# Two windowed attentions: pass-one and pass-two score matmuls on the two halves of TensorE's rows

### What is the reference?

```python
# attention of block L0: 8 sequences, both sides of the window
attn = jnp.einsum('bhqd,bhkd->bhqk', q, k) * HEAD_DIM ** -0.5
band = jnp.abs(idx[:, None] - idx[None, :]) <= 128
attn = jax.nn.softmax(jnp.where(band, attn, -jnp.inf), axis=-1)
out  = jnp.einsum('bhqk,bhkd->bhqd', attn, v)      # heads side by side, then @ Wo.T

# attention of block L1 (_swa), causal: block of 128 queries r against the 256 keys s of its own and the block before
scores = jnp.einsum('bhnre,bhnse->bhnrs', qb, kc) / np.sqrt(E)
band = (s >= r + 1) & (s <= r + W)                  # W = 128
attn = jax.nn.softmax(jnp.where(band, scores, -1e30), axis=-1)
out  = jnp.einsum('bhnrs,bhnse->bhnre', attn, vc)
```

### What does the change do?

- Queries and keys of a head, and under them the three rows of the maximum, now lie on 51 rows of one half of TensorE's rows (from 0 or from 64), with no zeroed half. The two memsets of `q_rows` and `k_rows` before the loads are gone.
- `both_passes` sets each pass-two matmul, on one half, beside a pass-one matmul on the other half.
- In query blocks with keys before them ("skewed"), pass one runs as four matmuls of 32 queries, each on 32 of TensorE's columns with its own stretch of keys: 288 keys (both sides) or 160 (causal). One mask matmul on the two 32-wide edges follows. DVE's maximum reads the same 288 or 160 columns.
- The matmuls that turn the maxima for the next group (`AT_MAX`) come after unit 2 of 8 (both sides) or 1 of 4 (causal) instead of after unit 0.
- In the attention of L0 the split of the maxima moves from DVE to Pool.
- All loops over the sequences are unrolled, on every engine.
- Each stage begins with 16 matmuls on constants, ahead of the wait for the loads.
- 24 small copies on Pool build the two edge masks with the other constants.

```diff
+                for name, first, last, heads in (("edge_both", "col_ge", "col_le", 1), ("edge_causal", "col_gt", "col_le", 2)):
+                    for r in range(0, P, 32):
+                        own = slice(r, r + 32)
+                        for m in range(heads):
+                            step(pool.tensor_copy(C[name][own, m, 0, :], C[first][own, 0, own]))
+                            step(pool.tensor_copy(C[name][own, m, 1, :], C[last][own, 0, own]))
...
-    MAX_ROW = 64 + ROWS
+    MAX_ROW = ROWS
+    BOTH = (0, 64)
...
-    AT_MAX, AT_SUMS = 0, (4 if RU == 2 else 2)
+    AT_MAX, AT_SUMS = (2, 4) if RU == 2 else (1, 2)
+    WARM = 16
+    REACH = 160 if causal else 288
...
+        skewed = (False, True, True, True)     # causal
+        skewed = (False, True, True, False)    # both sides
...
-                for g in range(2):
-                    copy_values(0, g)
-                group(0, 0)
-                with pool.Fori(0, nb - 1) as b:
+                if not causal:
+                    split(pool, 0)
...
+                        select(q, n)
+                        if n == 0 and q + 1 < NQ and not causal:
+                            split(pool, q + 1)
...
-                    for m, (hh, prl) in enumerate(heads):
-                        pe.matmul(bank[:, m * W:m * W + (k1 - k0) * P], qs[0:MAX_ROW, g, 0, prl, i * P:(i + 1) * P],
-                                  ks[0:MAX_ROW, g, hh, prl, k0 * P:k1 * P], start=(m == 0), stop=False,
-                                  skip_group_check=True)
+                    for j in parts:
+                        if skewed[i]:
+                            for c in range(0, P, 32):
+                                pe.matmul(bank[c:c + 32, j * W:j * W + REACH],
+                                          qs[rows, g, prls[j], i * P + c:i * P + c + 32],
+                                          ks[rows, g, prls[j], i * P + c - P:i * P + c - P + REACH],
+                                          start=(j == 0), stop=False, skip_group_check=True,
+                                          tile_position=(BOTH[hh], c))
+                        else:
+                            pe.matmul(bank[:, j * W:j * W + (k1 - k0) * P], qs[rows, g, prls[j], i * P:(i + 1) * P],
+                                      ks[rows, g, prls[j], k0 * P:k1 * P], start=(j == 0), stop=False,
+                                      skip_group_check=True)
+                    if skewed[i]:
+                        o = bank.rearrange("p (m x s) -> p m x s", m=per1, x=2)[:, :, :, 0:32]
+                        mm = pe.matmul(o, C["ident_bf"][:, :], edge[:, :, :, :], start=False, stop=False,
+                                       skip_group_check=True)
...
-                       ks[0:MAX_ROW + 6, g, hh, prl, k * P:(k + 1) * P],
-                       qs[0:MAX_ROW + 6, g, 0, prl, i0 * P:i0 * P + w], start=(m == 0), stop=False,
+                    rows = slice(BOTH[hh], BOTH[hh] + ROWS + 3)
+                        mm = pe.matmul(ps[:, 3 + v % 3, j * W:j * W + w], ks[rows, g, prls[j], k * P:(k + 1) * P],
+                                       qs[rows, g, prls[j], i0 * P:i0 * P + w], start=(j == 0), stop=False,
...
+                def both_passes(q, n, r):
+                    for j in range(per1):
+                        pass2(q, n, r, (j,))
+                        if q + 2 < NQ:
+                            pass1(q + 2, n, r, (j,))
...
+                for _ in range(WARM):
+                    pe.matmul(turn, C["ident_bf"][:, :], C["col_ge"][:, :, :].rearrange("p k c -> p (k c)"),
+                              start=True, stop=True)
...
-                dve.memset(ks[:, 2:4, :, :, :], 0.0).then_inc(s_ones, 1)
-                dve.memset(qs[:, :, :, :, :], 0.0).then_inc(s_ones, 1)
...
+                    w = REACH if skewed[i] else len(keys[i]) * P
```

More of the change, by code:

```diff
@@ L1276, in load, with max_rows @@
                         for hh in range(2):
[L1277 to L1281, removed]
+                            src = stack[b, 8 * hh + 2 * g:8 * hh + 2 * g + 2, :, :]
+                            sp.dma_start(dst[BOTH[hh]:BOTH[hh] + ROWS, g, :, :],
+                                         src.rearrange("h r n -> r h n")).then_inc(s_load[g], 16)
+                def max_rows(q):
                     sp.wait_ge(s_nrow, q + 1)
@@ L1285, in max_rows @@
                         hh, prl = hl // 2, hl % 2
[L1286 to L1299, removed]
+                        sp.dma_start(qs[BOTH[hh] + MAX_ROW:BOTH[hh] + MAX_ROW + 3, q % 4, prl, :],
+                                     nrow[3 * hl:3 * hl + 3, q % 2, :]).then_inc(s_mrow, 16)
+                    sp.wait_ge(s_mrow, q * 64 + 64)
                 for g in range(4):
                     load(0, g)
+                sp.wait_ge(s_ones, 1)
                 for hh in range(2):
[L1304 to L1310, removed]
+                    sp.dma_start(ks[BOTH[hh] + MAX_ROW:BOTH[hh] + MAX_ROW + 3, :, :, :].rearrange("r g p n -> r (g p n)"),
+                                 ones[:, :]).then_inc(s_one_rows, 16)
+                max_rows(0)
+                for q in range(NQ):
+                    if q + 1 < NQ:
+                        max_rows(q + 1)
+                    if q + 4 < NQ:
+                        sp.wait_ge(s_p2, (q + 1) * U2 * 2)
+                        load(q // 4 + 1, q % 4)
             @block.gpsimd
@@ new lines, in _ @@
+                if not causal:
+                    split(pool, 0)
+                pool.wait_ge(s_vz, 1)
+                for q in range(2):
+                    copy_values(q)
+                for q in range(NQ):
+                    if q + 2 < NQ:
+                        if q >= 2:
+                            pool.wait_ge(s_pv, (q - 1) * 4)
+                        copy_values(q + 2)
+                    for n in range(U2):
+                        select(q, n)
+                        if n == 0 and q + 1 < NQ and not causal:
+                            split(pool, q + 1)
@@ L1391, in pass2 @@
[L1391 to L1394, removed]
[L1395 to L1400 removed]
+                turn_free = None
@@ new lines, in take_turn, with pass1 @@
+                def take_turn(sem, value):
+                    nonlocal turn_free
+                    if turn_free:
+                        pe.wait_ge(*turn_free)
+                    turn_free = (sem, value)
+                def pass1(q, m, r, parts):
+                    i, prls = pairs1[m]
+                    g, u, hh = q % 4, q * U1 + 2 * m + r, 1 - r
+                    rows = slice(BOTH[hh], BOTH[hh] + ROWS)
+                    bank = ps[:, u % 3, :]
+                    k0, k1 = keys[i][0][0], keys[i][-1][0] + 1
+                    if 0 in parts:
+                        if m == 0 and r == 0:
+                            pe.wait_ge(s_load[g], (q // 4 + 1) * 64)
+                        if u >= 3:
+                            pe.wait_ge(s_max, u - 2)
+                    for j in parts:
[10 more added lines that the diff above has]
+                                      skip_group_check=True)
+                    if parts[-1] < per1 - 1:
+                        return
+                    if skewed[i]:
+                        o = bank.rearrange("p (m x s) -> p m x s", m=per1, x=2)[:, :, :, 0:32]
+                        mm = pe.matmul(o, C["ident_bf"][:, :], edge[:, :, :, :], start=False, stop=False,
+                                       skip_group_check=True)
+                    else:
+                        for k, mask in keys[i]:
+                            if mask:
+                                o = bank.rearrange("p (m w) -> p m w", w=W)[:, :, (k - k0) * P:(k - k0 + 1) * P]
+                                mm = pe.matmul(o, C["ident_bf"][:, :], C[mask][:, 0:per1, :], start=False,
+                                               stop=False, skip_group_check=True)
+                    mm.then_inc(s_p1, 1)
@@ L1451, in project_out @@
                     mm.then_inc(s_y, 1)
-                def group(b, g, first=False, last=False):
-                    q = b * 4 + g
+                for _ in range(WARM):
+                    pe.matmul(turn, C["ident_bf"][:, :], C["col_ge"][:, :, :].rearrange("p k c -> p (k c)"),
+                              start=True, stop=True)
+                for q in range(2):
+                    for m in range(U1 // 2):
+                        for r in range(2):
+                            pass1(q, m, r, range(per1))
+                    if q == 0:
+                        turn_max(0)
+                for q in range(NQ):
+                    b, g = divmod(q, 4)
                     for n in range(U2):
-                        pass2(q, g, n, 0)
-                        if not (last and g >= 2):
-                            pass1(b + (1 if g >= 2 else 0), q + 2, (g + 2) % 4, 2 * n)
+                        both_passes(q, n, 0)
                         if (n - LAG + 1) % RU == 0:
@@ L1479, in group @@
```

(134 more changed lines are left out.)

202 lines of the change are left out of this document (74 added, 128 removed).

### What does the profiler show before the change?

How to read it: one execution, slowest core, us unless ns; L and a number is a source line. 1 busy time by engine, 2 the same in 40 slices (tenths; PEclk the granted TensorE clock), 3 DMA queues, 4 the chain that set the end, 5 groups by cost and what they waited for, 6 DMA issues and landing times. The chain is left out here.

```text
span 2152.9 us, 42219 instructions
## 1 busy us (share of the span) xinstructions
PE 1550.3 (72%) x11456; PEld 917.3 (43%) x11472; DVE 1149.8 (53%) x3365; ACT 873.4 (41%) x1849; POOL 894.5 (42%) x1434
## 2 busy tenths in 40 slices
PE   3964899999787227876167999988598796029774
PEld 1332455555333014544034666644365463025543
DVE  5555777777546691110646777737587404771110
ACT  2534566666544142111153666646254232043110
POOL 3532344444244036877014555530244010047775
PEclk9977999999898658888588999977799898559887
DMA  1007011111002002333262111105332002003333
GB/s 50 0 5 264 25 38 38 38 42 33 1 10 66 13 1 67 60 60 45 55 234 54 46 45 51 47 2 183 99 115 73 10 0 79 0 28 63 60 60 65
DMA packets 131099, 119.73 MB, mean 56 GB/s; under 512 B 16499, under 2 KB 118264, under 8 KB 130986
## 3 DMA queue, kind: packets, MB, share of 16 engines
q1 hardware_dynamic: 108490, 102.00, 15.2%
q0 software_dynamic: 22528, 16.79, 5.8%
HBM read 63.31 MB, written 56.62 MB: 56 GB/s over the span
## 5 line engine op out<-in xcount | busy, mean ns | idle before, releaser
L1575 DVE TENSOR_REDUCE attw_minus_max<-attw_banks 128x1 f32<-128x384 f32 (+1 forms) x512 | 222.3, 485 | 68.6 <-PE attw_banks L1387 62.3
L1540 ACT ACTIVATE attw_weights<-attw_banks 128x384 f32<-128x384 f32 (+1 forms) x512 | 196.1, 435 | 92.3 <-PE attw_banks L1403 92.1
L1347 POOL TENSOR_SCALAR_AFFINE_SELECT attw_weights<-attw_weights 128x256 f32<-128x256 f32 x384 | 149.8, 406 | 191.0 <-ACT attw_weights L1540 190.3
L1575 DVE TENSOR_REDUCE two_minus_max<-two_banks 128x2 f32<-128x512 f32 (+1 forms) x256 | 154.7, 622 | 80.4 <-PE two_banks L1387 72.2
L1347 POOL TENSOR_SCALAR_AFFINE_SELECT two_weights<-two_weights 128x512 f32<-128x512 f32 x224 | 137.3, 634 | 140.0 <-ACT two_weights L1540 140.0
L1381 PE MATMUL attw_banks<-attw_k_rows,attw_q_rows 112*128 112x384 bf16 (+1 forms) x512 | 156.4, 306 | 37.4 <-DMA attw_k_rows<-k_stack 32.1
L1540 ACT ACTIVATE two_weights<-two_banks 128x512 f32<-128x512 f32 (+1 forms) x256 | 138.2, 541 | 88.1 <-PE two_banks L1403 87.2
L1403 PE MATMUL attw_banks<-attw_q_rows,attw_k_rows 118*128 118x384 bf16 (+1 forms) x512 | 154.2, 305 | 7.5 <-DMA attw_q_rows<-attw_max_rows 4.5
L1381 PE MATMUL two_banks<-two_k_rows,two_q_rows 112*128 112x256 bf16 (+1 forms) x512 | 93.3, 264 | 24.9 <-DMA two_k_rows<-k_stack 23.6
L846 POOL DMA_INDIRECT acc_rows<-ffn1m_y,ffn1m_ids_added x64 | 100.3, 1567 | 21.9 <-issue 19.4
L846 POOL DMA_INDIRECT acc_rows<-ffn0m_y,ffn0m_ids_added x64 | 100.0, 1562 | 22.0 <-issue 19.1
(11 more groups left out here) (532 smaller groups left out, 3693.7 us busy)
## 6 DMA issues: line engine op xcount, KB each, us to landing
two_q_rows<-q_stack SPq DMA_DIRECT2D x128, 96.0 KB, 2.2
two_k_rows<-k_stack SPq DMA_DIRECT2D x128, 96.0 KB, 2.3
attw_q_rows<-q_stack SPq DMA_DIRECT2D x64, 96.0 KB, 2.2
attw_k_rows<-k_stack SPq DMA_DIRECT2D x64, 96.0 KB, 2.2
q_stack<-two_parts SPq DMA_DIRECT2D x16, 384.0 KB, 2.6
k_stack<-two_parts SPq DMA_DIRECT2D x16, 384.0 KB, 3.0
acc_rows<-all_x SPq DMA_DIRECT2D x2, 2048.0 KB, 9.3
ffn0m_w<-in_F SPq DMA_DIRECT2D x16, 256.0 KB, 3.1
```

What stands on the lines that cost most here:

```text
L1347: ins = pool.affine_select(out=o, in_=o, compare_op=ALU.is_ge, fill=0.0, base=base, pattern=[[0, per2], [over_q, P]], channel_multiplier=o ...
L1540: act.activation(pt[:, (g * U2 + n) % NB, hh * per1 * w:(hh + 1) * per1 * w] .rearrange("p (h w) -> p h w", w=w), src, ACT.Exp, scale=SCAL ...
L1575: dve.tensor_reduce(nmax[:, g % 2, i, at:at + per1], ps[:, (g * U1 + n) % 3, :].rearrange("p (m w) -> p m w", w=W)[:, :, 0:w], AXX, ALU.ma ...
```

### How long did it take before?

| | |
|---|---|
| time, median of 3 (lowest, highest) | 2156.47 us (2155.01, 2170.05) |
| span of the profiled execution | 2152.9 us |
| PE busy, whole span | 1550.3 us (72%) |
| DVE, ACT, POOL busy, whole span | 1149.8, 873.4, 894.5 us |
| steady part of `attw` (229 to 563 us): PE, DVE, ACT, POOL busy | 322.29, 252.11, 227.60, 161.22 of 334 us |
| steady part of `two` (1154 to 1425 us): PE, DVE, ACT, POOL busy | 256.31, 183.38, 169.26, 147.26 of 271 us |

### What was predicted before the run?

The prediction took TensorE to bound both attentions, with the later maxima chain as a new limit. Gains of 55 us in `attw`, 19 us in `two` and 12 us at stage starts summed to 86 us: 2070 us, range 2025 to 2115.

### What happened to the run time?

The kernel now needs 17.7% more time.

The changed kernel takes 2540.56 us (2537.92 to 2547.23, four runs) against 2159.86 us for the kernel before in the same comparison: ratio 1.1765, 95% interval 1.1728 to 1.1802. It is slower by 380.7 us.

A forecast was written before the change was run, and what follows sets the result against it.

The forecast's parts named there:

- TensorE bounds both attentions: Steady parts of `attw` and `two`: TensorE busy 322.3 of 334 us and 256.3 of 271 at granted clock 0.99.
- A skewed unit of pass one costs 0.12 + 0.03 instead of 0.27 us: Pass one of both attentions: four 32-column tiles run side by side, saving 1.0 us a group in `attw`, 1.4 in `two`.
- some tenths of a microsecond a group: Both attentions: cost put on switches between tiled and full matmuls, from 0.15 instead of 0.06 us before the first tiled matmul.
- the 1.0 us that I had counted as gained: First attention, `attw`: saving per group expected from running pass one of skewed units as 32-column tiles.
- If the halves overlap, 1 us more goes: Both attentions: if matmuls on the two row halves overlap, pass one hides behind pass two, saving 1 us more.
- The clock: Both attentions: durations were taken at TensorE's granted clock of 0.99, with a falling clock only in the way to slower.
- The way to the other side that I named: Both stages: no overlap, switches drain the array, late maxima idle TensorE, clock falls; 2175 us; slower by over 1%: 0.03.
- The later maxima set a floor of 8.4 and 8.0 us a group: Chain turning the maxima to rows, started later: bounds a group at 8.4 us in `attw`, 8.0 in the causal stage.
- my 3.0 + 5.0: Causal group: 5.0 us for the maxima chain, starting after half a group, added to 3.0 for a floor of 8.0 us.
- my rows: Profile rows of the kernel before: turning the maxima to their rows landing, 1250.59 to 1254.47, plus about 1 us landing.
- the 7.9 us a group that I forecast: Causal stage `two`: expected group time, against 8.5 us before, gaining 0.6 x 32 = 19 us.
- The memsets and the warm start give 6 us a stage: Start of each stage: dropping memsets ahead of the loads and starting warm saves about 6 us a stage, 12 us.

### Why was the prediction wrong?

I forecast 2070 us, faster by 4%; the kernel took 2540.56 us against 2159.86, slower by 17.6%.

**The main cause.** The changed kernel runs both attentions mostly at TensorE's lower clock, 1.2 GHz: granted clock 0.57 and 0.50 in the two steady parts, 0.99 before. With only the rest of the change (unrolled loops, later maxima, split on Pool) the steady parts took 320 and 272 us at a clock of 1.00; with the whole change 547 and 458. At full clock a group of the changed kernel costs 11.57 us in the first attention (seen in two of its short stretches at 1.00), which would be 370 us for the stage. For the causal one an estimate is 297 us: the 419 us of the run with nine added matmuls a unit, less these matmuls. So of the 413 us by which the two stages grew over those with only the rest of the change, the clock took about 177 + 161 = 338 us and the changes of array shape about 50 + 25 = 75 us, by these estimates. What shows the clock as the cause: adding four matmuls on zeros to each unit (nine in the causal attention) raised the granted clock to 0.98 and 0.99, and the kernel went from 2540.56 to 2461.4 us while doing 4,352 matmuls more. The Trainium skill, "TensorE: Matmul & The Clock Gate", Part 1, says that "the default state is throttled, and activity releases the throttle"; the runs agree, with 0.57 and 0.50 before the added matmuls and 0.98 and 0.99 with them, and they add that TensorE was busy in 456.52 of 458 us by the profile while granted only 0.50.

**What brought the clock down.** A unit (a pass-two matmul, two in the causal attention, with the pass-one matmuls and masks beside it) alternates between array shapes: a half of the rows by 128 columns, a half by 32 columns, and the full array for the mask. Each change of shape leaves about 0.1 us with nothing streaming, at either clock. A skewed unit (one whose pass one is cut into 32-column tiles) streams 0.31 us out of 0.64 at full clock; before, it streamed nearly all of 0.45. Neither half of the change brings the clock down to stay: it needed both. With half rows and no tiles the stages ran at 0.88 and 0.95 (at 0.50 first, for 83 us in the first attention, and then at 1.00), with the tiles on the full rows at 1.00 and 0.97. In the causal stage the tiles on full rows stream the same columns as the changed kernel in about the same time, 9.3 us a group against an estimated 9.4 at full clock, and yet the clock was 0.97 against 0.50. So the gaps alone aren't the cause there; the use of half the rows has a part in it, or the one change of shape more in a unit. How much each weighs isn't shown. The Trainium skill, "TensorEngine Tiling (Array Packing)", Key Properties, says that a change of tiling mode, unlike a change of tile, drains the engine; the 0.11 us before the tiles and before the mask agree with it.

Step by step:

- *TensorE bounds both attentions.* Right: it is busy for 544.7 of 547 and 456.5 of 458 us afterwards too.
- *A skewed unit of pass one costs 0.12 + 0.03 instead of 0.27 us.* Wrong, and the first step that failed. I took the columns and put the changes of array shape at some tenths of a microsecond a group. At full clock the first units of the stage, where pass one stands alone, take 0.37 us each, and the whole unit with pass two went from 0.45 to 0.64. Three changes of shape a unit, eight such units a group, are 2.4 us, against the 1.0 us that I had counted as gained. That four 32-column matmuls run side by side was right: with the way to the mask they take 0.24 us, of which 288 columns are 0.12. Timeline of PE in the kernel after:

```profile
214.40 0.30 PE L1389 MATMUL attw_banks<-attw_k_rows,attw_q_rows 48*32 48x288 bf16 x4
214.64 0.20 PE L1402 MATMUL attw_banks<-all_edge_both,all_ident_bf 128*128 128x64 bf16 x1
214.77 0.30 PE L1389 MATMUL attw_banks<-attw_k_rows,attw_q_rows 48*32 48x288 bf16 x4
```

- *If the halves overlap, 1 us more goes.* They overlap only when both matmuls have one shape. The pair of 384 columns on the two halves starts at one instant when pass one isn't tiled (0.49 us a unit with full masks), but pass two and the 32-column tiles of pass one ran one after the other, 0.27 us apart. The tiles took away the overlap that the halves were laid out for.
- *The clock.* I summed every duration at a granted clock of 0.99, as if it belonged to the stage; it belonged to the dense stream of before. This step carried most of the error, about 338 us. The way to the other side that I named had both parts, drains and a falling clock, but ended at 2175 us, and a time slower by over 1% had a chance of 0.03. It also let the clock fall because TensorE waits for the maxima; the clock fell with TensorE hardly waiting.
- *The later maxima set a floor of 8.4 and 8.0 us a group.* Not reached in the changed kernel, whose groups take 17 and 14 us. It does exist, and a little higher in the causal stage than I put it: with only the rest of the change, the wait for the rows of the maxima costs TensorE 13.4 us there. In one group the turning starts 3.47 us into the group, and 5.20 us later (1203.44 to 1208.64 us) pass two is released, 8.67 us in all against my 3.0 + 5.0. (From my rows the chain came to 3.88 us and about 1 us of landing, so 4.9 us, which I wrote as 4.8 and used as 5.0; the landing took 1.1 us in this group, from 1207.53 to 1208.64.) So the 7.9 us a group that I forecast lay below it, even at full clock.
- *The memsets and the warm start give 6 us a stage.* Not shown, though the program outside the two steady parts became 12 us shorter in all. The first attention's first pass-two matmul starts at 228.9 us before and at 229.4 us afterwards, so nothing was gained there; about 6 us of the 12 lie between the two steady parts and about 6 behind the causal one, where no attention starts. That the totals agree is luck.

The costs of the two halves of the change don't add up. Against 2144.76 us with neither, the half rows alone gave 2197.16 us and the 32-column tiles alone 2189.54 us, 52 and 45 us more, at a granted clock of 0.88 and 0.95, and 1.00 and 0.97. Together they gave 396 us more: only together did the clock stay down in both stages.

Open: how much the half rows and how much the gaps do to the clock. Every matmul that brought it back here used all rows, so added columns on half the rows, the run that would tell, is missing. Without masks and tiles, half-row pairs ran at 0.96 in the first attention and at 0.58 in the causal one. They can run at full clock, but what tells the two stages apart wasn't isolated.

### What carries over to other kernels?

Count changes of array shape in the order of TensorE's program before counting saved columns: here each cost 0.1 us, as much as 240 columns at 2.4 GHz, so masks and passes that alternate should share one shape or be grouped by shape. Durations read at a granted clock of 1.00 carried over here only as long as the new order kept that clock, so a saving of columns that leaves gaps or uses fewer rows should be priced at 1.2 GHz as well. The busy share didn't show it (456.52 of 458 us at a clock of 0.50): read the granted clock of the stretch. If it has fallen, adding matmuls in a shape already in use, here the full array of the masks, is a fast test of whether the clock costs the time.

### What did the runs show of the hardware that was not expected?

- Removing all mask matmuls from the half-row version without tiles made its causal stage slower: 295 us at a clock of 0.58 against 277 us at 0.95 with the masks.
- One program ran at either clock. In the changed kernel's first attention, whose groups repeat the same matmuls, the clock rose from 0.50 to 1.00 five times and fell back after 7 to 21 us; each rise came within 5 us of the eight f32 matmuls of the output projection, at 318, 383, 455, 519 and 743 us. With four added matmuls a unit the causal stage ran at 0.50 up to 1620 us and at 1.00 from 1640 us, with 331 matmuls in 40 us at the first level and 798 in 60 us at the second.
- With the same columns and about the same gaps, the causal stage ran at 0.97 with its matmuls on all rows (half of them zeroed) and at 0.50 with them on half the rows.
- Half-row matmuls and 32-column tiles on the other half didn't run side by side, though they share no row of the array: they start 0.27 us apart, at 324.34 and 324.61 us. Two 128-column-wide ones did, with both starting at 408.14 us.
